# Transposing x1 by VectorE squares and SBUF transfers in place of TensorE, with a new order of the turn

**Profiler page.** The page is one execution under the profiler, slowest core; times in us unless marked ns, Lnnn a source line. Parts: engine busy times, 40 slices in busy tenths (PEclk is TensorE's granted clock), DMA queues, the critical chain, the costliest instruction groups (busy, mean ns, idle before and its releaser), DMA issues.

```text
span 433.7 us, 7566 instructions
## 1 busy us (share of the span) xinstructions
PE 424.5 (98%) x2688; PEld 384.5 (89%) x2688; DVE 349.6 (81%) x931; ACT 280.5 (65%) x569; POOL 193.7 (45%) x159
## 2 busy tenths in 40 slices
PE   7999999999999999999999999999999999999994
PEld 6889899898988989899898988989899898988993
DVE  4878598796969879698796969879698796969796
ACT  4685675767757586675767757586675767743673
POOL 3373454625436363454625436363454625432031
PEclk9999999999999999999999999999999999999998
DMA  7803106023060410506023060411506023010102
GB/s 258 276 37 109 38 2 193 3 66 129 2 195 2 122 73 36 159 0 195 2 72 123 0 196 0 138 59 44 153 0 195 0 72 123 2 50 1 51 0 98
DMA packets 15733, 35.49 MB, mean 82 GB/s; under 512 B 1744, under 2 KB 3024, under 8 KB 15696
## 3 DMA queue, kind: packets, MB, share of 16 engines
q1 hardware_dynamic: 15120, 34.48, 24.9%
q10 hardware_dynamic: 576, 0.52, 0.4%
HBM read 26.61 MB, written 8.39 MB: 81 GB/s over the span
## 4 chain that ended last, share of the span: by engine, by line
PE 92%; DVE 3%; issue 1%; DMA 1%; ACT 1%; POOL 0%; POOLq 0%; DVEq 0%; ACTq 0%
PE psum L428 20%; PE psum L355 19%; PE psum L331 19%; PE psum L317 10%; PE psum L412 10%; PE psum L282 7%; PE psum L286 3%; PE psum L461 3%; DMA adj<-in_adj_t 1%; DVE adj_l L781 1%; DVE wgt L838 0%; DVE wgt_l L830 0%; PE psum L263 0%; DVE x_h L779 0%; DVE y_l L798 0%
## 5 line engine op out<-in xcount | busy, mean ns | idle before, releaser
L905 POOL TENSOR_TENSOR adj_l<-adj,adj_h 128x512 fp32r<-128x512 f32 x56 | 72.2, 1302 | 117.1 <-ACT adj_h L545 117.1
L428 PE MATMUL psum<-v_l,wgt_h 128*128 128x258 f32 x240 | 67.7, 282 | 0.0
L428 PE MATMUL psum<-v_h,wgt_l 128*128 128x258 f32 x240 | 67.7, 282 | 0.0
L428 PE MATMUL psum<-v_h,wgt_h 128*128 128x258 f32 x240 | 67.6, 282 | 0.0
L938 POOL TENSOR_TENSOR x1b<-x,bv 128x1024 f32<-128x1024 f32 x16 | 38.2, 2389 | 52.3 <-DVE u L694 51.1
L681 DVE TENSOR_TENSOR t_l<-psum,t_h 128x512 fp32r<-128x512 f32 x32 | 22.1, 692 | 43.7 <-ACT t_h L549 43.7
L639 ACT ACTIVATE wgt<-psum,c_key 128x512 f32<-128x512 f32 x60 | 41.0, 682 | 21.6 <-PE psum L331 21.4
L617 ACT ACTIVATE wgt_h<-wgt 128x512 fp32r<-128x512 f32 x60 | 37.7, 628 | 16.2 <-DVE wgt L846 16.2
L355 PE MATMUL psum<-adj_h,x_h 128*128 128x512 f32 x120 | 47.7, 401 | 0.3 <-POOL x_l L925 0.3
L331 PE MATMUL psum<-x1t_l,y_h 128*128 128x512 f32 x120 | 46.9, 391 | 0.0
L355 PE MATMUL psum<-adj_l,x_h 128*128 128x512 f32 x120 | 46.4, 391 | 0.3 <-DVE adj_l L781 0.3
(11 more groups left out here) (115 smaller groups left out, 1190.5 us busy)
## 6 DMA issues: line engine op xcount, KB each, us to landing
adj<-in_adj_t SPq DMA_DIRECT2D x64, 256.0 KB, 5.3
xin<-in_x SPq DMA_DIRECT2D x15, 512.0 KB, 6.1
out<-yout SPq DMA_DIRECT2D x15, 512.0 KB, 3.0
xin<-in_x ACTq DMA_DIRECT2D x4, 128.0 KB, 5.8
wq_f<-in_wq_bq SPq DMA_DIRECT2D x1, 258.0 KB, 5.9
w_f<-in_w SPq DMA_DIRECT2D x1, 256.0 KB, 4.8
wk_f<-in_wk SPq DMA_DIRECT2D x1, 256.0 KB, 5.2
wv_f<-in_wv_t SPq DMA_DIRECT2D x1, 256.0 KB, 6.6
```

The costliest lines, as they stand in the source:

```text
L428: last = nc.tensor.matmul(psum[:, Q_BANK[q], 0:VCOLS], st[:, k, q * P:(q + 1) * P], mv[:, k, :], start=(k == 0 and n == 0), stop=(k == BLO ...
L905: nc.gpsimd.tensor_tensor(adj_l[:, k, :], adj[:, m % RING, k, :], as32(adj_h[:, k, :]), ALU.subtract).then_inc(adjl_out, 1)
```

**Starting point.**

| what | before |
|---|---|
| median of 3 runs | 435.65 us (435.56 to 435.97) |
| the profiled execution's own time | 435.7 us |
| its span in the profile | 433.7 us |
| TensorE matmul busy | 424.5 us, 98% of the span |
| VectorE busy | 349.6 us, 81% |
| ScalarE busy | 280.5 us, 65% |
| GpSimd busy | 193.7 us, 45% |
| DMA engines, mean of queue q1 | 24.9% of 16 engines' span |
| one adjacency load of 256 KB, issue to landing | 5.3 us |
| chain of work that ended last | TensorE 92%, VectorE 3% |

**Task.**

```python
t = a @ x;  o = relu(t @ W0) * mask(x)
x1 = layernorm(x + o)
q = x1 @ Wq.T + bq;  k = x1 @ Wk.T + bk;  v = x1 @ Wv.T + bv
w = a * exp(q @ k.T)
out = layernorm(x1 + (w / w.sum(axis=2, keepdims=True)) @ v)
```

**Patch.** In graphs 1 to 14 the eight TensorE transposes are gone. VectorE transposes every 32 x 32 square of x1 in one instruction (x1 to x1s); sixteen SBUF-to-SBUF transfers, issued from SyncE's queue, put the squares at their places in x1t_f, and ScalarE and VectorE split x1t_f instead of PSUM. Graphs 0 and 15 keep TensorE's transposes. A middle turn is now Y (m), O (m + 1), V, S (m), first half of T (m + 2), Q (m), second half of T (m + 2). Q goes by keys first in all turns but the last. The banks of V, S and Q are assigned anew, and with them the waits; the statistics of u move to the end of the turn, the sum of x1 and the value bias (x1b, GpSimd) is made a turn earlier, and the loads of adjacency m + 3 are issued in turn m. Three weight tiles now share memory with wgt. The core of the diff:

```diff
+        def v_bank(m):
+            return [6, 7, 2, 3] if is_last(m) else [6, 7, 4, 5]
...
+        def s_bank(m, half=0):
+            if is_last(m):
+                return ([0, 1, 4, 5], v_bank(m))[half]
+            return [0, 1, 2, 3]
+        def q_bank(m):
+            return [0, 1, 6, 7] if is_last(m) else [4, 5, 6, 7]
...
+        def is_moved(m):
+            return exists(m) and not is_first(m) and not is_last(m)
+        def turned(m, c):
+            if is_moved(m):
+                return x1t_f[:, c, :].rearrange("p (g k j) -> p k g j", g=GROUPS, k=BLOCKS)
+            return psum[:, x1t_bank(m)[c], :].rearrange("p (k g j) -> p k g j", g=GROUPS, k=BLOCKS)
...
+            def move_squares(m):
+                reach(sp, x1s_out, m - 1, 1, 1)
+                reach(sp, x1tl_out, m - 1, 2, 2)
+                for g in range(GROUPS):
+                    for b in range(GROUPS):
+                        sp.dma_start(x1t_f[b * SQUARE:(b + 1) * SQUARE, :, g * P:(g + 1) * P],
+                                     x1s[g * SQUARE:(g + 1) * SQUARE, b::GROUPS, :, :].rearrange("p c k j -> p c (k j)")
+                                     ).then_inc(x1t_moved, 16)
             def turn(m):
-                if exists(m) and exists(m + 2):
+                if exists(m) and is_moved(m + 1):
+                    move_squares(m + 1)
+                if exists(m + 1) and exists(m + 3):
                     for k in range(BLOCKS):
-                        reach(sp, wgt_out, m - 1, 4, k + 1)
-                        load_adj(m + 2, k)
-                    reach(sp, r_out, m, 2, 2)
-                    if is_first(m):
-                        sp.wait_ge(xsum_out, 1)
-                    load_x(m + 2)
+                        reach(sp, wgt_out, m, 4, k + 1)
+                        load_adj(m + 3, k)
...
-                    if k == 2 and is_last(m + 1):
-                        reach(pe, r_out, m + 1, 2, 2)
+                    if k == 2 and not is_last(m):
+                        reach(pe, yl_out, m, 2, 2)
...
-                    if k == 2 and exists(m + 1):
-                        reach(pe, tl_out, m + 1, 2, 2)
+                    if k == 2:
+                        reach(pe, r_out, m + 1, 2, 2)
...
             def make_t(m, f):
+                reach(pe, exp_out, m - 2, 4, f + 1)
...
-                if is_last(m):
-                    reach(pe, x1tl_out, m - 1, 2, 2)
-                else:
-                    reach(pe, vl_out, m - 1, 2, 2)
+                reach(pe, exp_out, m - 2, 4, 4)
                 for half in range(2):
...
                     make_y(m)
+                if is_first(m + 1):
+                    fold_weights()
+                    pe.wait_ge(w0h_out, 1)
+                    pe.wait_ge(w0l_out, 1)
+                if exists(m + 1):
+                    make_o(m + 1)
+                if exists(m):
                     if is_first(m):
                         pe.wait_ge(bias_out, 1)
                         pe.wait_ge(wvh_out, 1)
                         pe.wait_ge(wvl_out, 1)
-                    if is_last(m + 1):
-                        make_o(m + 1)
                     make_v(m)
                     if is_last(m):
                         make_last_scores(m)
                     else:
                         make_scores(m)
-                if exists(m + 1) and not is_last(m + 1):
-                    if is_first(m + 1):
-                        fold_weights()
-                        pe.wait_ge(w0h_out, 1)
-                        pe.wait_ge(w0l_out, 1)
-                    make_o(m + 1)
                 if is_last(m + 1):
                     make_x1t(m + 1, 0)
                     make_x1t(m + 1, 1)
+                if is_first(m + 2):
+                    make_first_t()
+                elif exists(m + 2):
+                    make_t(m + 2, 0)
                 if is_last(m):
                     make_last_attention(m)
-                elif is_last(m + 1):
+                elif exists(m):
                     make_attention(m, range(BLOCKS), (0, 1))
                     make_attention(m, (0, 1), (2, 3))
                     make_attention(m, (2,), (2, 3))
                     make_attention(m, (3,), (2, 3))
-                elif exists(m):
-                    for q in range(BLOCKS):
-                        make_attention(m, (q,))
-                if is_first(m + 2):
-                    make_first_t()
-                elif exists(m + 2):
-                    make_t(m + 2, 0)
+                if exists(m + 2) and not is_first(m + 2):
+                    make_t(m + 2, 1)
                 if is_first(m + 1):
-                    make_t(m + 2, 1)
                     pe.wait_ge(id_in, 16)
                     make_x1t(m + 1, 0)
                     make_x1t(m + 1, 1)
                     fold_biases()
-                elif exists(m + 1) and exists(m + 2):
-                    make_x1t(m + 1, 0)
-                    make_x1t(m + 1, 1)
-                    make_t(m + 2, 1)
...
+                        if later and pair == 0:
+                            split_adj(m + 2, 3)
+                    if after:
+                        scale_x1(m + 1, 0)
...
                                              bias=c_key[:, k:k + 1]).then_inc(exp_out, 1)
-                        if is_last(m + 1) and k < 2:
-                            scale_x1(m + 1, k)
-                        if k:
+                        if k == 0:
+                            scale_x1(m + 1, 1)
+                        else:
                             split_weights(k - 1)
                     split_weights(BLOCKS - 1)
...
+                def split_x1t():
+                    for c in range(CHUNKS):
+                        if is_moved(m + 1):
+                            act.wait_ge(x1t_moved, 16 * GROUPS * GROUPS * (m + 1))
+                        else:
+                            reach(act, x1t_mm, m + 1 if is_first(m + 1) else 1, 2, c + 1)
+                        nc.scalar.activation(by_node(x1t_h, c), turned(m + 1, c), ACT.Copy).then_inc(x1th_out, 1)
...
+                if later:
+                    split_t(m + 2, 0)
                 if exists(m - 1) and not is_last(m - 1):
                     normalise(m - 1, 0)
                     normalise(m - 1, 1)
...
+                if after and not is_last(m + 1):
+                    split_x1t()
...
+                    nc.vector.tensor_tensor(by_node(x1t_l, c), turned(m, c), as32(by_node(x1t_h, c)),
                                             ALU.subtract).then_inc(x1tl_out, 1)
...
+            def turn_squares(m):
+                reach(dve, x1_out, m, 2, 2)
+                reach(dve, x1_out_act, m, 2, 2)
+                nc.vector.transpose(x1s[:, :, :, :].rearrange("p b k j -> p k b j"),
+                                    x1[:, :, :].rearrange("p k (b j) -> p k b j", b=SQUARES)).then_inc(x1s_out, 1)
...
+                if now:
+                    for fo in range(CHUNKS):
                         reach(dve, yh_out, m, 2, fo + 1)
...
+                if finish:
+                    find_shift(m - 1, 0)
+                    find_shift(m - 1, 1)
+                if after:
                     add_input(m + 1)
...
-                if is_last(m + 1):
-                    normalise_first(m + 1)
-                if finish:
-                    find_shift(m - 1, 0)
-                    find_shift(m - 1, 1)
+                        if after:
+                            normalise_first(m + 1, pair)
+                elif after:
+                    normalise_first(m + 1, 0)
+                    normalise_first(m + 1, 1)
+                if now and is_moved(m + 1):
+                    turn_squares(m + 1)
...
+                if now and later:
+                    split_t(m + 2, 0)
+                if now and after:
                     split_x1t(m + 1)
...
                     reach(dve, norm_out, m - 1, 2, 2)
                     invert_sums(m, range(BLOCKS))
                     add_attention(m, range(BLOCKS))
+                    sum_statistics(m, range(BLOCKS))
+                    find_variances(m, (0, 1))
...
+            def add_bias(m):
+                if is_first(m):
+                    pool.wait_ge(bv_in, 16)
+                reach(pool, x1_out, m, 2, 2)
+                reach(pool, x1_out_act, m, 2, 2)
+                reach(pool, u_out, m - 1, 4, 4)
+                nc.gpsimd.tensor_tensor(x1b[:, :, :], x1[:, :, :],
+                                        bv[:, :].unsqueeze(1).to_broadcast([P, BLOCKS, FEATURES]),
+                                        ALU.add).then_inc(x1b_out, 1)
             def turn(m):
-                if exists(m):
-                    if is_first(m):
-                        pool.wait_ge(bv_in, 16)
-                    reach(pool, x1_out, m, 2, 2)
-                    reach(pool, x1_out_act, m, 2, 2)
-                    reach(pool, u_out, m - 1, 4, 4)
-                    nc.gpsimd.tensor_tensor(x1b[:, :, :], x1[:, :, :],
```

(151 more changed lines are left out.)

23 lines of the change are left out of this document (7 added, 16 removed).

**Forecast.** TensorE was taken to bound the middle turns, busy all 26.00 us. From 435.65 us, 11.2 us of transposes leave, giving 424.4; 1.6 us for small waits makes 426.0 us, range 423.3 to 432.5.

**Outcome.** New time over old: 1.2174, so slower.

| what | before | after |
|---|---|---|
| median of 4 runs | 435.62 us (435.56 to 435.97) | 530.69 us (527.42 to 532.33) |
| ratio to before | | 1.2174, 95% interval 1.2156 to 1.2192 |
| span of the profiled execution | 433.7 us | 530.5 us |
| TensorE matmul busy | 424.5 us | 449.7 us |
| one middle turn, from Y to Y | 26.00 us | 32.72 us |

The turn is a mean of fourteen: Y began at 25.21 and, fourteen turns later, at 389.17 us before, at 24.96 and 483.04 us after. 14 x 6.72 = 94.1 us of the 96.8 us that the span grew by.

What follows compares the result with a forecast made beforehand.

Steps and rivals of the forecast that it cites:

- What leaves TensorE: In graphs 1 to 14 the eight transposes between two matmuls of T go: 0.80 us a graph, 11.2 us in all.
- The step that failed: the transfers: Sixteen SBUF-to-SBUF transfers before the split: they have from 13.9 to about 21 us after Y starts; no row prices them.
- all small waits: Allowance for TensorE's small waits on the new chain: 1.6 us over the whole run.
- that end: End of VectorE's squares after x1: by 13.9 us from the start of Y, about two 512-element operations of 0.68 us.
- The strongest other side: Squares or transfers overrun, VectorE hands weights or t_l late: 1.2 us in each of 14 turns, 441 us; slower 0.13.
- the tightest place: Next turn: statistics of u end just before t_l, which O needs about 2.7 us after Y starts.

**Why the prediction was wrong.**

The forecast was 426.0 us, in a range of 423.3 to 432.5; 530.7 us were measured. The main cause: the sixteen SBUF-to-SBUF transfers of a graph are issued one after the other from one queue at about 0.6 us each, 10.2 to 11.3 us in a row. The transposed x1 comes too late, so Y, the first product of the next turn, waits 3.7 to 4.9 us in each of 14 turns, and TensorE's granted clock then falls: its mean during Y is 0.50 to 0.65. The wait is made longer by VectorE's order, which puts the split of the transposed x1 ahead of u, the step that frees the PSUM banks that Y writes; with u made first the kernel took 481.9 us.

- **What leaves TensorE: right.** The 0.80 us of eight transposes in each of 14 graphs are off its path; it runs 2,576 matmuls instead of 2,688.
- **The sum of the loss.** TensorE was busy 424.5 us before; less 11.2 us of transposes, the same matmuls took 413.3. After the change they took 449.7, so 36.4 us more, at a mean granted clock of 0.924 instead of 0.997; 64.6 of the 449.7 us ran at 0.50, where half the time is lost, and that makes 32.3. Its idle time went from 9.2 us (433.7 - 424.5) to 80.8 us (530.5 - 449.7), 71.6 us more, which is Y waiting for u (61.2, of which 1.1 in the last turn) and Q waiting for the last weights (10.6), within 0.2. Q's wait follows from the late transfers too: with eight transfers a graph it was 1.8 us. 71.6 + 36.4 - 11.2 = 96.8 us, the whole growth of the span.
- **The step that failed: the transfers.** The prediction gave them from 13.9 to about 21 us after the start of Y, 7 us, said that no row prices them, and put nothing into the sum but 1.6 us for all small waits. In one middle turn, counted from Y, the squares ended at 15.7 us (1.5 us of it Y's own lost clock), so that end was sized well, and the squares took 1.25 us against an estimate of about 1.4. The issuing alone then took 11.1 us, and the last landing came 1.3 us after it, 28.1 us after the start of Y instead of 21. What was missing is the price of an issue, and the trace of before held one in the rows of SyncE's queue:

```profile
171.69 0.34 SPq L244 DMA_DIRECT2D out<-yout  x1
172.07 3.28 SPq L209 DMA_DIRECT2D adj<-in_adj_t  x4
175.40 0.43 SPq L200 DMA_DIRECT2D xin<-in_x  x1
```

  One issue took 0.34 us (512 KB), 0.43 us (512 KB) and, as a mean of four, 0.82 us (256 KB) there; the median of all 64 adjacency loads was 0.43 us. As an estimate, sixteen times 0.43 is 6.9 us, all of the 7 us of room before anything has landed. The transfers' own 0.6 us stood in no row of before.
- **Count, not bytes: shown.** With eight transfers of 32 KB a graph the kernel took 441.2 us and eight issues 5.1 us; with sixteen of 16 KB, the same bytes, it took 537.1 us and the issues 11.2 us. Both kernels leave half of the transposed x1 as it was; the compute engines do the same work.
- **Not the new order by itself: shown.** With the order, the banks and the squares kept, but TensorE transposing between the halves of Q and no transfer issued, the kernel took 437.5 us, 1.0043 of before, with TensorE busy in all of a 25.95 us turn.
- **The strongest other side named the right cause at a fraction of its size, and other waits.** It had the transfers or the squares overrun their room and VectorE, which works in order, hand over the weights or t_l late, with 1.2 us in each of 14 turns and 441 us. What came late was u: Y's wait was 4.3 us on the mean, and the clock was not in the sum at all. That VectorE's program puts the split ahead of u cost 48.8 of the 95.1 us: with u made first the kernel took 481.9 us, still with 1.8 us of waiting for the transfers in each turn.
- **The small waits were sized too low as well.** With eight transfers most middle turns took about 25.6 us instead of 26.0, half of the 0.80 us taken out, because O, the product behind Y, waited 0.4 us for t_l, the low part of T's result, 13 times, 5.4 us. The prediction called this the tightest place and allowed 1.6 us for all small waits. So the gain would probably have stayed under 11.2 us even with the transfers in time; no run shows it for the full work, and spreading the issues over several queues was not tried.

The Trainium skill, "DMA: Bandwidth & Descriptors", section "Anatomy of one DMA — SWDGE (gpsimd) path", puts most of the fixed 2 us or so of one DMA down to completion. The page describes another queue; on SyncE's the trace has 1.9 us from the start of an issue to its landing, near that in size, 1.3 us of it behind the issue. The same section lists about 50 ns for the sequencer's dispatch. On SyncE's queue an issue held the queue for 0.6 us, and it is this part that adds up.

**What to carry to other kernels.**

Before work moves from an engine to many small transfers, read the issuing queue's own rows, multiply the price of one issue by their number, and set that against the room of the chain; the landing time and the bytes of one transfer do not show it. When the result of a late transfer feeds an engine that works in order, everything behind it in that program is late too: here moving one split behind u was worth 48.8 us. Price a gap on TensorE with the clock after such gaps, read from several rows, and not by the gap alone.

**What the runs showed of the hardware.**

- An issue held SyncE's queue for a median of 597 ns with an SBUF-to-SBUF transfer of 32 KB, 591 ns with one of 16 KB, and 430 ns with a load of 256 KB in the changed kernel: it did not go by the bytes. Why the small transfers took longer than the loads stays open.
- After 4.54 us without a matmul Y ran at a granted clock of 0.50, 1.2 of 2.4 GHz, for 5.28 us in one turn; over the fourteen turns, after 3.7 to 4.9 us, the mean during Y was 0.50 to 0.65. With u made first, after 1.2 to 2.4 us, it was 1.00 in nine turns and 0.61 or 0.62 in five.
- VectorE's transpose of 128 x 1024 elements, 32 squares in each group of 32 partitions, took 1,245 ns, a little less than two subtractions of 128 x 512 (0.69 us each). The Trainium skill, "Vector Engine (DVE) Microarchitecture Reference", section "The reshape front-end and per-opcode configuration", states one element per cycle per lane for the 32 x 32 transpose. The trace shows no cycles; it is in line with that in so far as the transpose took 1.22 ns per element of a partition, against 1.35 ns of the subtraction, an ordinary pass.
